# One product for two remainders: high and low parts of h side by side in an attention layer

**Profile.** One profiled execution on the slowest core, in us unless ns is written; L12 is line 12 of the kernel. 1 busy time (PEld: TensorE's weight loads), 2 busy tenths in 40 slices (PEclk: granted clock), 3 DMA queues, 4 the chain that ended last, 5 costly groups with the idle time before them and its releaser, 6 DMA issues.

```text
span 226.7 us, 4491 instructions; the slowest of 8 cores (222.6 to 226.7 us)
## 1 busy us (share of the span) xinstructions
PE 207.2 (91%) x1717; PEld 120.8 (53%) x1717; DVE 168.9 (75%) x303; ACT 141.4 (62%) x206; POOL 38.8 (17%) x69
## 2 busy tenths in 40 slices
PE   2469897795999999999999999999999999999993
PEld 1269862342555555555555555555555555555551
DVE  2589977869999955999997489999638696552005
ACT  3497788579999644787986286799516284442000
POOL 2478800650000005500000420000006000000000
PEclk9999999996799999999999999999999999999999
DMA  6999999999990002999920199200005942000004
GB/s 137 346 259 169 147 151 135 133 197 193 154 160 9 0 3 38 161 152 203 214 72 1 18 165 193 93 0 3 0 3 83 171 126 89 3 0 3 0 0 185
DMA packets 13433, 23.62 MB, mean 104 GB/s; under 512 B 995, under 2 KB 7139, under 8 KB 13412
## 3 DMA queue, kind: packets, MB, share of 16 engines
q0 software_dynamic: 8640, 14.68, 43.3%
q1 hardware_dynamic: 4624, 8.65, 12.2%
q10 hardware_dynamic: 148, 0.01, 0.0%
HBM read 21.24 MB, written 4.19 MB: 112 GB/s over the span
## 4 chain that ended last, share of the span: by engine, by line
PE 75%; DMA 7%; POOL 6%; issue 4%; DVE 3%; ACT 3%; DVEq 0%; SPq 0%; POOLq 0%; ACTq 0%
PE acc L815 21%; PE acc L816 21%; PE acc L817 21%; DMA mask<-gate_row 4%; PE acc_rest L828 3%; PE acc_rest L832 3%; DMA x_sb<-in_x 3%; PE acc_rest L830 3%; POOL rstd L327 2%; ACT open_d L380 1%; POOL mask L307 1%; PE acc L864 1%; POOL var_eps L322 1%; POOL shift L331 1%; POOL minus_mean L324 1%
## 5 line engine op out<-in xcount | busy, mean ns | idle before, releaser
L815 PE MATMUL acc<-h_hi,prob_hi 128*128 128x460 f16 x256 | 92.3, 361 | 0.9 <-DVE prob_lo L639 0.9
L817 PE MATMUL acc<-h_hi,prob_lo 128*128 128x460 f16 x256 | 92.4, 361 | 0.0
L816 PE MATMUL acc<-h_lo,prob_hi 128*128 128x460 f16 x256 | 92.3, 361 | 0.0
L420 ACT ACTIVATE prob<-score,dots 128x512 f32<-128x512 f32 x64 | 43.4, 715 | 21.9 <-DVE score L632 21.9
L646 DVE SCALAR_TENSOR_TENSOR prob_lo<-prob,prob_hi 128x1024 f16<-128x1024 f32 x31 | 37.8, 1220 | 11.5 <-ACT prob_hi L435 11.5
L435 ACT ACTIVATE prob_hi<-prob 128x1024 f16<-128x1024 f32 x31 | 32.8, 1057 | 16.7 <-PE acc L817 14.5
L817 PEld LDWEIGHTS acc<-h_hi,prob_lo 128*128 128x128 f16 x256 | 25.0, 98 | 25.6 <-issue 1.1
L313 POOL DMA_DIRECT2D mask<-gate_row x12 | 15.7, 1852 | 125.9 <-ACT gate_row L409 125.9
L815 PEld LDWEIGHTS acc<-h_hi,prob_hi 128*128 128x128 f16 x256 | 24.9, 97 | 20.5 <-DVE prob_lo L639 1.4
L816 PEld LDWEIGHTS acc<-h_lo,prob_hi 128*128 128x128 f16 x256 | 25.0, 98 | 19.0 <-issue 0.7
L632 DVE SCALAR_TENSOR_TENSOR score<-s_row,d_steep,mask 128x512 f32<-128x512 f32 x48 | 33.8, 745 | 1.7 <-DMA mask<-gate_row 1.7
(11 more groups left out here) (72 smaller groups left out, 195.8 us busy)
## 6 DMA issues: line engine op xcount, KB each, us to landing
mask<-in_adj POOLq DMA_DIRECT2D x16, 512.0 KB, 17.2
mask<-gate_row POOLq DMA_DIRECT2D x12, 512.0 KB, 9.0
x_sb<-in_x SPq DMA_DIRECT2D x8, 512.0 KB, 9.1
out<-x_sb SPq DMA_DIRECT2D x16, 256.0 KB, 3.0
w_src_b<-in_w_src SPq DMA_DIRECT2D x1, 256.0 KB, 12.0
score<-in_w_dst ACTq DMA_DIRECT2D x1, 2.0 KB
score<-in_b ACTq DMA_DIRECT2D x1, 0.0 KB
w_sb<-in_w ACTq DMA_DIRECT2D x1, 4.0 KB, 6.4
```

The lines of the kernel that those rows point to most:

```text
L420: nc.scalar.activation(prob[:, q % 2, half, :], score[:, q % 2, half, :], ACT.Exp, bias=dots[:, j, 0:1]).then_inc(prob_ready, 1)
L815: nc.tensor.matmul(out_main, p_hi, hi[:, 0:MAIN], start=start, stop=False)
L816: nc.tensor.matmul(out_main, p_hi, lo[:, 0:MAIN], start=False, stop=False)
L817: last = nc.tensor.matmul(out_main, p_lo, hi[:, 0:MAIN], start=False, stop=stop)
```

**Old kernel.**

- median of 3 runs: 228.75 us (226.72 to 229.09)
- profiled execution, its own time: 228.53 us
- its span, slowest core (1): 226.7 us
- spans of the 8 cores: 222.6 to 226.7 us
- PE (TensorE matmul) busy: 207.2 us, 91%
- PEld (weight load) busy: 120.8 us, 53%
- DVE (VectorE) busy: 168.9 us, 75%
- ACT (ScalarE) busy: 141.4 us, 62%
- POOL (GpSimd) busy: 38.8 us, 17%

**Computes.**

```python
# x (8, 2048, 512) float32, adj (8, 2048, 2048) int32
h = jnp.maximum(_layernorm(x, axis=-1), 0.0)
s_src = jnp.einsum('bnh,h->bn', h, attn_w_src)
s_dst = jnp.einsum('bnh,h->bn', h, attn_w_dst)
scores = leaky_relu(s_src[:, :, None] + s_dst[:, None, :] + attn_b[0], negative_slope=0.2)
scores = jnp.where(adj + eye == 0, -jnp.inf, scores)
attn = softmax(scores, axis=-1)
out = x + jnp.einsum('bij,bjh->bih', attn, h)
```

**Modification.** The high and low parts of h become two halves of one tensor, h_parts, beside each other for each tile j. One matmul with the high probabilities as weights reads the last 53 columns of both parts (two regions of the moving tensor) and writes 106 columns of acc_rest; a second with the low probabilities adds into the first 53 of them. An output tile's region of acc_rest is thus 106 columns wide: 53 with high and cross terms and 53 with the low part of h. The low part's 513th column, which is now read too, is set to zero by one more ScalarE instruction. At a block's finish VectorE adds first the four left halves and then, behind a semaphore, the four right halves.

```diff
-        h_hi = sb("h_hi", [P, T, HC], F16)
-        h_lo = sb("h_lo", [P, T, HC], F16)
+        h_parts = sb("h_parts", [P, T, 2, HC], F16)
+        h_hi = h_parts[:, :, 0, :]
+        h_lo = h_parts[:, :, 1, :]
...
         def rest_at(w):
 
-            return w * (REST + 1)
+            return w * 2 * (REST + 1)
...
+            nc.scalar.activation(h_lo[:, :, H:HC], minus_half[:, :, 0:HC - H], ACT.Copy, scale=0.0).then_inc(ones_column_ready, 1)
...
             def finish_rest(b):
                 dve.wait_ge(inv_ready, b + 1)
-                for w in range(W):
-                    n = FIRST[b] + w
-                    own = x_sb[:, n, MAIN:H]
-                    c = rest_at(w)
-                    last = nc.vector.scalar_tensor_tensor(own, acc_rest[:, c:c + REST], inv_sum[:, n:n + 1], own,
-                                                          ALU.mult, ALU.add)
-                last.then_inc(rest_added, 1)
+                for part in range(2):
+                    if part == 1:
+                        dve.wait_ge(rest_half_added, b + 1)
+                    for w in range(W):
+                        n = FIRST[b] + w
+                        own = x_sb[:, n, MAIN:H]
+                        c = rest_at(w) + part * (REST + 1)
+                        last = nc.vector.scalar_tensor_tensor(own, acc_rest[:, c:c + REST], inv_sum[:, n:n + 1], own,
+                                                              ALU.mult, ALU.add)
+                    last.then_inc(rest_added if part == 1 else rest_half_added, 1)
...
                 if u == 0:
-                    pe.wait_ge(ones_column_ready, 1)
+                    pe.wait_ge(ones_column_ready, 2)
...
                     for w in range(W):
                         p_hi, p_lo = halves(w)
                         c = rest_at(w)
-                        rest = acc_rest[:, c:c + REST + 1]
-
-                        nc.tensor.matmul(rest, p_hi, hi[:, MAIN:H + 1], start=start and w == 0, stop=False,
-                                         skip_group_check=True)
-                        nc.tensor.matmul(acc_rest[:, c:c + REST], p_hi, lo[:, MAIN:H], start=False, stop=False,
-                                         skip_group_check=True)
-                        last = nc.tensor.matmul(rest, p_lo, hi[:, MAIN:H + 1], start=False, stop=stop,
-                                                skip_group_check=True)
+                        nc.tensor.matmul(acc_rest[:, c:c + 2 * (REST + 1)], p_hi, h_parts[:, j, :, MAIN:H + 1],
+                                         start=start and w == 0, stop=False, skip_group_check=True)
+                        last = nc.tensor.matmul(acc_rest[:, c:c + REST + 1], p_lo, hi[:, MAIN:H + 1], start=False,
+                                                stop=stop, skip_group_check=True)
```

More of the change, by code:

```diff
@@ L200, in gnn_layer @@
         inv_ready = sem("inv_ready")
+        rest_half_added = sem("rest_half_added")
         rest_added = sem("rest_added")
```

**Outcome.** Slower: a run takes 0.52% more time than it did.

| | before | after |
|---|---|---|
| median of 22 runs each | 228.18 us (226.72 to 229.09) | 228.93 us (228.18 to 230.82) |
| ratio | 1 | 1.0052, 95% interval 1.0037 to 1.0067 |
| span of the profiled core | 226.7 us | 228.1 us |
| matmuls | 1717 | 1461 |
| PE busy | 207.2 us | 206.8 us |

The change makes the kernel slower by 0.52%, 1.2 us (0.8 to 1.5), although 256 matmuls are gone. The ratio is estimated from the single runs and not from the medians, whose quotient is 1.0033. In some executions the cores of one die show a lower granted clock and the time is longer, and every ratio here leaves those out.

What follows compares the result with a forecast made beforehand. It took TensorE to set the pace once the products run, with VectorE's extra additions exposed at the first boundary and the end. -0.5 + 0.6 + 0.85 = about +0.9 us gave 229.6 us, between 227.6 and 231.2.

Steps and rivals of the forecast that it cites:

- The small products are not held by a fixed cost: TensorE's 52- and 53-column products: each holds its columns (53 are 22.1 ns) plus 2 to 3 ns for the instruction.
- The strongest way to the other side: TensorE's small products hold more than their columns; fusing two saves a 25 ns slot 256 times, 6.3 us; about 223.8 us.
- The fear on the forecast's own side: Fused product on TensorE: a moving operand in two regions could cost some ns per product, 1 to 2 us in all.
- -0.5 us: TensorE's fused products: about 2.5 ns of instruction less 0.4 ns for one more column, saved 256 times.
- TensorE stalls about 0.6 us: First block boundary: VectorE's doubled additions free the first main bank at 96.4, after TensorE needs it at 95.81.
- The second and third boundary fit in slack: VectorE was idle before the reciprocal at these two boundaries, so about 0.85 us of extra additions fits there.
- +0.85 us in full: Kernel's end: the last store waits for VectorE's main finishes, behind TensorE's last product, so the extra additions count whole.

**Why the prediction was right in direction and size, and where a term missed.**

The main cause of the slowdown is VectorE's four further additions at each block's finish, in the two places where they are on the path: 0.85 us behind the last reciprocal and 0.66 us of stall at the first block boundary. TensorE's saving of about 0.6 us pays back two fifths. With the right halves' additions left out everywhere the kernel is faster than before, ratio 0.9964 (0.9941 to 0.9987); with them added to the old layout and the old three products it is slower by as much as the changed kernel or more, 1.0059 (1.0026 to 1.0092). The change itself measured 1.0052 (1.0037 to 1.0067), which is +1.2 us; the forecast was +0.9 us, and 229.6 us against a median of 228.93 us. Part of the gap in the absolute time lies in the base: the forecast built on 228.75 us, the median of three runs, and over 22 runs it is 228.18 us.

**"The small products are not held by a fixed cost": held as far as the sum used it, but not shown as a rule.** In the second and third block, over all eight cores, the mean distances between starts are 25.9, 25.1 and 25.1 ns for the three products of 53, 52 and 53 columns before, 76.1 ns together, and 48.2 and 26.2 ns for the 106 and 53 columns after, 74.4 ns together (the granted clock is 1.00 there, 2.4 GHz). The strongest way to the other side, a whole slot of 25 ns saved 256 times and 223.8 us, is refuted: 256 instructions went, and 1.7 ns went with each and not 25, because the one product of 106 columns holds nearly as long as two of 53. Whether the small ones hold their columns and 3 to 4 ns (53 columns at 2.4 GHz are 22.1 ns) or a fixed time near 25 ns, the traces do not tell: the product of 52 columns is no shorter than those of 53, and no narrower one of this kind ran. The Trainium skill, page "TensorE: Matmul & The Clock Gate", section "Back-to-back issue gap", gives N / 2.4 + 2.5 ns as the gap of an isolated matmul at full clock, an estimate of 46.7 ns for 106 columns; the traces have 1.5 ns more. The same section gives about 25 ns as the floor for up to 64 columns; the traces agree, with 25.1 to 25.9 ns. It also says that in a stream of weight loads and matmuls the formula is too low, with 81 ns at 128 columns; here each product has its own weight load, and those of 128 columns hold 55 to 56 ns. The fear on the forecast's own side, that a moving operand in two regions costs 1 to 2 us in all, did not come true: the 1.5 ns are 0.4 us over 256 products if all of it is the two regions' doing, which no run shows.

**"-0.5 us" on TensorE: near the measured 0.6 us in sum, by two errors that offset each other, which is luck.** The forecast took 2.1 ns off for each of 256 removed instructions, in all four blocks alike, and nothing for the layout. The first error is that the layout gives nothing. With the layout alone, products and additions as they were, each of the last three blocks was 0.08 us shorter, 0.24 us together. The second is the fused product's share: it gave 1.6 ns an instruction, 0.10 us in each of these blocks, and hardly anything in the first. TensorE does not set the pace there: it waits 1.4 us or more for VectorE's low halves of the probabilities, and a shorter TensorE only waits a little longer. From the first 460-column product to the first reciprocal the gain was 0.04 to 0.05 us on the cores with the shortest wait, and about 0.1 us on cores whose granted clock was 0.50 for 3.4 us (from the fourth unit to the first reciprocal 34.41 us before and 34.31 us after). So the saving is three times 0.18 to 0.19 us and 0.05 to 0.1 us, 0.6 to 0.65 us, of which fusing gave 0.3 to 0.35 us where 0.5 us was forecast.

**"TensorE stalls about 0.6 us" at the first boundary: held, by two waits where one was named.** The forecast took the whole stall from the first main bank. TensorE in fact waits first 0.35 us for the shared remainder bank and then 0.29 us for the main bank, with a few hundredths more just behind. The sum is the same, since the later release sets where it resumes. The distance from the first reciprocal to the second gives 0.66 us, and 0.69 us against the changed kernel with the right halves' additions left out (41.87 and 41.18 us).

**"The second and third boundary fit in slack": held.** There VectorE was idle for 0.83 and 1.75 us before the reciprocal, and both blocks behind them became shorter by 0.18 and 0.19 us. With the additions alone on the old layout both took 43.08 and 42.19 us, as before. The same 0.85 us of work costs nothing there.

**"+0.85 us in full" at the end: held exactly.** Reciprocal to the end of the last addition took 3.44 us before and 4.29 us after. Leaving out the four additions of the last block alone brought 3.44 us back, and the ratio to 0.9990 (0.9969 to 1.0011). The size was readable ahead: four additions in 0.81 us, one of them 0.26 us long, are 0.18 us from start to start. The Trainium skill, page "VectorE: DVE Perf Modes", section "The TRN2 errata", gives 120 cycles and one for each element at 0.96 GHz from PSUM to SBUF, an estimate of 179 ns for 52 elements; the trace agrees, with 182 ns from start to start.

**What stays open.** The terms that the traces show sum to -0.6 + 0.66 + 0.85 = about +0.9 us, inside the measured interval of 0.8 to 1.5 us, so no further cost is needed; one of a few tenths of a microsecond ahead of the first reciprocal is not excluded either. The interval cannot be narrowed from the traces, since cores reach their first reciprocal anywhere from 89.7 to 93.9 us before and from 89.1 to 94.2 us after. Two things in the first block make much of that scatter, in both kernels. TensorE's wait for the low halves of the probabilities, which begins near 50 us, lasts 1.4 us on some cores and 3.2 us on the slowest one before (the line below). On that core the granted clock fell during this idle time, at 52.8 us, from 1.00 to 0.50 (1.2 GHz), and rose again at 59.6 us. The slowest core after shows the same, a wait of 3.3 us and 6.8 us of half clock.

```profile
53.65 0.23 PE L828 MATMUL acc_rest<-h_hi,prob_hi 128*128 128x53 f16 x1 [3.20 <-DVE prob_lo L646]
```

Also open is why the layout shortens a block by 0.08 us. Where it does is shown: with the layout alone, the mean distance between starts of 460-column products goes from 194.36 to 194.01 ns over the second and third block of all eight cores, which times 192 such products a block is 0.07 us.

**What to carry to other kernels.**

Count a fused matmul by the distance between starts, not by instructions or mean durations: where two small products together hold hardly longer than one with the columns of both (50 against 48 ns here), fusing them saves only a nanosecond or two each. Work moved to another engine must be priced at each place where it occurs; the same 0.85 us was free at two boundaries, cost 0.66 us at one where VectorE was late, and cost its full length at the end. A saving is priced in the same way: it counts in the blocks where its engine sets the pace, and here not in the first. Distances between two events of the same core, here the reciprocals, resolve hundredths of a microsecond where the total time scatters by over 2 us.

**What the runs showed that was not expected.**

Placing the high and low part of h beside each other, with not one product changed, shortened each of the last three blocks by 0.08 us (41.39 to 41.31, 43.08 to 43.00, 42.19 to 42.11 us) on all eight cores. The product over two regions of 53 columns held 48.2 ns, 4.0 ns more than its columns at 2.4 GHz, where the 460-column products hold 2 to 3 ns more than theirs. So the fusion kept only some 1.6 ns of each instruction that it removed (0.10 us over 64 of them in a block). The first block kept almost nothing, since TensorE waits for VectorE there.
